# Six in 64 column blocks: exponents formed by ScalarE and TensorE in PSUM instead of by VectorE

**Profiler page.** How to read it: one execution, slowest core, us unless ns; L and a number is a source line. 1 busy time by engine, 2 the same in 40 slices (tenths; PEclk the granted TensorE clock), 3 DMA queues, 4 the chain that set the end, 5 groups by cost and what they waited for, 6 DMA issues and landing times.

```text
span 1357.6 us, 21868 instructions
## 1 busy us (share of the span) xinstructions
PE 1110.5 (82%) x8688; PEld 443.7 (33%) x8688; DVE 1271.7 (94%) x1269; ACT 1121.0 (83%) x1031; POOL 132.3 (10%) x107
## 2 busy tenths in 40 slices
PE   2517677889798888889898888889898888999996
PEld 1502223333333333333333333333333333434332
DVE  6989999999999999999999999999999999989663
ACT  5868898899888988889898998889888897787664
POOL 0010000020000300031000400031000400030021
PEclk8758988999999999999999999999999999999999
DMA  9588786666666665666565665666665664331000
GB/s 248 201 310 298 276 303 231 218 247 227 217 218 213 236 223 213 217 219 234 215 227 210 234 243 207 222 216 243 216 220 216 233 232 169 127 140 63 1 13 5
DMA packets 55031, 278.26 MB, mean 205 GB/s; under 512 B 21136, under 2 KB 21136, under 8 KB 22160
## 3 DMA queue, kind: packets, MB, share of 16 engines
q1 hardware_dynamic: 53616, 272.66, 57.4%
q0 software_dynamic: 1312, 4.20, 1.0%
HBM read 274.74 MB, written 2.10 MB: 204 GB/s over the span
## 4 chain that ended last, share of the span: by engine, by line
DVE 40%; ACT 22%; issue 21%; PE 13%; DMA 2%; DVEq 1%; POOL 0%; SPq 0%; ACTq 0%; POOLq 0%
DVE expo L539 34%; ACT weights L337 16%; PE acc L702 7%; PE dens L714 4%; ACT codes L329 3%; DVE dump L502 2%; DMA adj_buf<-in_adj 2%; PE masked_ps L687 2%; DVE chunk_max L502 1%; ACT codes L297 1%; ACT s_rows L303 1%; ACT sumsT L349 0%; DVE full_sums L551 0%; DVE var L443 0%; PE aux L728 0%
## 5 line engine op out<-in xcount | busy, mean ns | idle before, releaser
L337 ACT ACTIVATE weights<-expo,s_cols 128x1024 f32<-128x1024 f32 (+1 forms) x576 | 600.4, 1053 | 184.1 <-DVE expo L539 173.5
L539 DVE SCALAR_TENSOR_TENSOR expo<-u_rows,v_cols,masked_ps 128x1024 f32<-128x1024 f32 (+1 forms) x576 | 642.3, 1156 | 45.8 <-PE masked_ps L687 45.7
L702 PE MATMUL acc<-weights,ent 128*64 128x512 f32 x2048 | 515.3, 619 | 121.0 <-ACT weights L337 108.4
L502 DVE CUSTOM_DVE_ANT_0 dump<-s_rows,codes 128x2048 uint8<-128x2048 bf16 x256 | 591.1, 2310 | 13.4 <-ACT codes L329 13.4
L329 ACT ACTIVATE codes<-adj_buf 128x2048 fp8e4<-128x2048 int32 x256 | 485.1, 1896 | 20.7 <-DMA adj_buf<-in_adj 20.5
L687 PE MATMUL masked_ps<-shifts,codes 128*128 128x128 bf16 x4096 | 305.7, 221 | 65.4 <-DVE expo L539 49.7
L687 PEld LDWEIGHTS masked_ps<-shifts,codes 128*128 128x128 fp8e4 x4096 | 234.4, 98 | 305.4 <-DVE expo L539 245.9
L714 PE MATMUL dens<-weights,ones 128*32 128x512 f32 x2048 | 276.4, 612 | 0.0
L702 PEld LDWEIGHTS acc<-weights,ent 128*64 128x64 f32 x2048 | 123.6, 137 | 297.5 <-ACT weights L337 148.7
L268 POOL TENSOR_TENSOR h_tile<-h_tile,full_sums 128x512 f32<-128x512 f32 (+1 forms) x9 | 21.1, 2348 | 969.4 <-DVE full_sums L577 969.4
L714 PEld LDWEIGHTS dens<-weights,ones 128*32 128x32 f32 x2048 | 40.6, 109 | 214.6 <-issue 214.6
(11 more groups left out here) (89 smaller groups left out, 236.8 us busy)
## 6 DMA issues: line engine op xcount, KB each, us to landing
adj_buf<-in_adj SPq DMA_DIRECT2D x256, 1024.0 KB, 4.7
ent<-in_L_gnn_entity_embs SPq DMA_DIRECT2D x4, 512.0 KB, 6.8
codes<-in_x SPq DMA_DIRECT2D x4, 512.0 KB, 8.5
x_tile<-in_x POOLq DMA_DIRECT2D x7, 256.0 KB, 5.8
out<-h_tile POOLq DMA_DIRECT2D x7, 256.0 KB, 5.9
x_tile<-in_x POOLq DMA_DIRECT2D x2, 128.0 KB, 4.4
out<-h_tile POOLq DMA_DIRECT2D x2, 128.0 KB, 3.3
a_sb<-in_L_gnn_a SPq DMA_DIRECT2D x2, 0.2 KB, 2.3
```

The lines of the kernel that those rows point to most:

```text
L337: nc.scalar.activation(weights[:, n, cols], expo[:, s % NZ, 0:width(s // NJ)], ACT.Exp, bias=s2_cols[:, s % NJ:s % NJ + 1]).then_inc(weigh ...
L502: dve.tensor_tensor_reduce(out=dump[:, q % 2, :], in0=s2_rows[:, c * CH:(c + 1) * CH], in1=codes[:, code_slot(g, c), k, :].bitcast(U8), sc ...
L539: dve.scalar_tensor_tensor(out=expo[:, s % NZ, 0:w], in0=u_rows[:, g % 2, 0:w], scalar=v_cols[:, j:j + 1], in1=masked_ps[:, s % 2, 0:w], o ...
L702: pe.matmul(acc[odd * F:(odd + 1) * F, h * BANK:(h + 1) * BANK], ent[:, j + odd, 0:F], weights[:, n, cols.start + h * BANK:cols.start + (h ...
```

**Timings so far.**

| | before |
|---|---|
| median of three runs | 1361.43 us |
| the profiled execution: its time | 1359.38 us |
| its span | 1357.6 us |
| VectorE (DVE) busy | 1271.7 us, 94% |
| ScalarE (ACT) busy | 1121.0 us, 83% |
| TensorE (PE) matmuls busy | 1110.5 us, 82% |
| mean DMA rate | 205 GB/s |
| chain that ended last, by engine | DVE 40%, ACT 22%, issue 21%, PE 13% |

**Computes.**

```python
h = jnp.maximum(_layernorm(x, axis=-1), 0.0)          # x: (8192, 64)
Wh, We = h @ W, entity_embs @ W                       # 64 features
scores = (Wh @ a1)[:, None] + (We @ a2)[None, :]      # (8192, 8192)
e = jnp.where(scores > 0, scores, 0.2 * scores)
e = jnp.where(adj > 0, e, -9e15)
attention = softmax(e, axis=1)
h_prime = attention @ entity_embs + h
return x + elu(h_prime)
```

**Change tried.** In the first seven groups, steps 9, 19, 29, 39, 49 and 59 of 64 no longer go through VectorE. For such a step TensorE first writes the PSUM buffer with two 512-column matmuls that open the accumulation (`clear_step`), ScalarE writes Relu(u - v) over it (`make_relu`), TensorE adds the masks onto that, and ScalarE reads the exponential from PSUM, with s2 + v as its bias instead of s2. ScalarE's Relu of step s+2 follows the exponential of step s. VectorE makes two small tables more (`relu_cols`, `exp_cols`). `dump`, the output of the maxima that nobody reads, has one buffer instead of two, and each maximum waits for the one before it.

```diff
+    ON_ACT = (9, 19, 29, 39, 49, 59)
...
-        dump = sb("dump", [P, 2, CH], U8)
+        dump = sb("dump", [P, CH], U8)
...
+        def on_act(s):
+            return s // NJ < NG - 2 and s % NJ in ON_ACT
...
             def make_weights(s):
                 n, cols = weight_slot(s)
-                act.wait_ge(exponent_ready, s + 1)
+                j, w = s % NJ, width(s // NJ)
                 if last_user[s] is not None:
                     act.wait_ge(summed, summed_by[last_user[s]])
-                nc.scalar.activation(weights[:, n, cols], expo[:, s % NZ, 0:width(s // NJ)], ACT.Exp,
-                                     bias=s2_cols[:, s % NJ:s % NJ + 1]).then_inc(weights_ready, 1)
+                if on_act(s):
+                    act.wait_ge(masked, s + 1)
+                    nc.scalar.activation(weights[:, n, cols], masked_ps[:, s % 2, 0:w], ACT.Exp,
+                                         bias=exp_cols[:, j:j + 1]).then_inc(weights_ready, 1)
+                else:
+                    act.wait_ge(exponent_ready, dve_count[s + 1])
+                    nc.scalar.activation(weights[:, n, cols], expo[:, dve_count[s] % NZ, 0:w], ACT.Exp,
+                                         bias=s2_cols[:, j:j + 1]).then_inc(weights_ready, 1)
+
+            def make_relu(s):
+                g, j = s // NJ, s % NJ
+                act.wait_ge(cleared, act_steps.index(s) + 1)
...
+                nc.scalar.activation(masked_ps[:, s % 2, 0:width(g)], u_rows[:, g % 2, 0:width(g)], ACT.Relu,
+                                     bias=relu_cols[:, j:j + 1]).then_inc(relu_ready, 1)
...
                     make_weights(s)
+                    if on_act(s + 2):
+                        make_relu(s + 2)
                     later(s)
...
-                if q >= 2:
-                    dve.wait_ge(maxed, q - 1)
+                if q >= 1:
+                    dve.wait_ge(maxed, q)
...
                 for s in range(steps_by(q - 1), steps_by(q)):
-                    make_exponent(s)
+                    if not on_act(s):
+                        make_exponent(s)
                     later(s)
...
+            def await_buffer(s):
+                if s >= 2 and on_act(s - 2):
+                    pe.wait_ge(weights_ready, s - 1)
+                elif s >= 2:
+                    pe.wait_ge(exponent_ready, dve_count[s - 1])
+
+            def clear_step(s):
+                await_buffer(s)
+                for h in range(HALVES[s // NJ]):
+                    last = pe.matmul(masked_ps[:, s % 2, h * BANK:(h + 1) * BANK], ident_bf[:, :],
+                                     s2_rows[:, 0:BANK], start=True, stop=False)
+                last.then_inc(cleared, 1)
+
             def mask_step(s):
...
-                if s >= 2:
-                    pe.wait_ge(exponent_ready, s - 1)
+                if on_act(s):
+                    pe.wait_ge(relu_ready, act_steps.index(s) + 1)
+                else:
+                    await_buffer(s)
...
-                                     shifts[:, g % 2, k, :], start=True, stop=True)
+                                     shifts[:, g % 2, k, :], start=not on_act(s),
+                                     stop=not on_act(s) or k % FT == FT - 1)
...
             for s in range(0, NS, 2):
                 g, j = s // NJ, s % NJ
+                if on_act(s + 1):
+                    mask_step(s + 1)
                 for n in (s + 2, s + 3):
-                    if n < NS:
+                    if n < NS and on_act(n):
+                        clear_step(n)
+                    elif n < NS:
                         mask_step(n)
                 sum_pair(s)
```

More of the change, by code:

```diff
@@ L76, in graph_attention_kernel @@
         v_cols = sb("v_cols", [P, NJ])
+        relu_cols = sb("relu_cols", [P, NJ])
+        exp_cols = sb("exp_cols", [P, NJ])
         u_cols = sb("u_cols", [P, NT])
@@ L142, in graph_attention_kernel @@
         sums_copied, sums_turned, turn_taken = sem("sums_copied"), sem("sums_turned"), sem("turn_taken")
+        cleared, relu_ready = sem("cleared"), sem("relu_ready")
         bare_ready, full_step, y_ready = sem("bare_ready"), sem("full_step"), sem("y_ready")
@@ L192, in graph_attention_kernel @@
             summed_by.append(count)
+        def on_act(s):
+            return s // NJ < NG - 2 and s % NJ in ON_ACT
+        on_dve = [s for s in range(NS) if not on_act(s)]
+        dve_count = [0]
+        for s in range(NS):
+            dve_count.append(dve_count[-1] + (0 if on_act(s) else 1))
+        act_steps = [s for s in range(NS) if on_act(s)]
         def chunk_of(q):
@@ L333, in make_weights @@
                 n, cols = weight_slot(s)
-                act.wait_ge(exponent_ready, s + 1)
+                j, w = s % NJ, width(s // NJ)
                 if last_user[s] is not None:
                     act.wait_ge(summed, summed_by[last_user[s]])
-                nc.scalar.activation(weights[:, n, cols], expo[:, s % NZ, 0:width(s // NJ)], ACT.Exp,
-                                     bias=s2_cols[:, s % NJ:s % NJ + 1]).then_inc(weights_ready, 1)
+                if on_act(s):
[9 more added lines that the diff above has]
+                act.wait_ge(cleared, act_steps.index(s) + 1)
+                if s == act_steps[0]:
+                    act.wait_ge(consts_ready, 3)
+                nc.scalar.activation(masked_ps[:, s % 2, 0:width(g)], u_rows[:, g % 2, 0:width(g)], ACT.Relu,
+                                     bias=relu_cols[:, j:j + 1]).then_inc(relu_ready, 1)
             def copy_u(g, h):
@@ L485, in make_consts @@
                                   ALU.subtract).then_inc(consts_ready, 1)
+                dve.wait_ge(consts_ready, 1)
+                dve.tensor_scalar(relu_cols[:, :], v_cols[:, :], -1.0, None, ALU.mult).then_inc(consts_ready, 1)
+                dve.tensor_tensor(exp_cols[:, :], s2_cols[:, :], v_cols[:, :], ALU.add).then_inc(consts_ready, 1)
                 dve.tensor_scalar(u_cols[:, :], s1x08[:, :], big[:, 0:1], None, ALU.subtract).then_inc(s1_step, 1)
@@ L499, in take_max @@
                     dve.wait_ge(s2_copied, (c + 1) * CH // GR)
-                if q >= 2:
-                    dve.wait_ge(maxed, q - 1)
-                dve.tensor_tensor_reduce(out=dump[:, q % 2, :], in0=s2_rows[:, c * CH:(c + 1) * CH],
+                if q >= 1:
+                    dve.wait_ge(maxed, q)
+                dve.tensor_tensor_reduce(out=dump[:, :], in0=s2_rows[:, c * CH:(c + 1) * CH],
                                          in1=codes[:, code_slot(g, c), k, :].bitcast(U8), scale=1.0, scalar=LOWEST,
@@ L536, in make_exponent @@
                     dve.wait_ge(u_copied, first_half[g + 1])
-                if s >= NZ:
-                    dve.wait_ge(weights_ready, s - NZ + 1)
-                dve.scalar_tensor_tensor(out=expo[:, s % NZ, 0:w], in0=u_rows[:, g % 2, 0:w],
+                if dve_count[s] >= NZ:
+                    dve.wait_ge(weights_ready, on_dve[dve_count[s] - NZ] + 1)
+                dve.scalar_tensor_tensor(out=expo[:, dve_count[s] % NZ, 0:w], in0=u_rows[:, g % 2, 0:w],
                                          scalar=v_cols[:, j:j + 1], in1=masked_ps[:, s % 2, 0:w],
```

**Outcome.** Run time went down by 1.5%.

The changed kernel takes 1339.99 us in the median of four runs (1339.23 to 1344.37), beside 1360.94 us for the kernel before in its four runs. The ratio is 0.9853, with a 95% interval from 0.9839 to 0.9868: 21 us less.

The account below looks back on a forecast made before the run. The prediction took VectorE to bound the kernel where the change acts. Full steps 14 us, steps without the wait about 5, half-width steps 2, less about 1 for the dump buffer: 20 us saved, so 1341 us, range 1320 to 1357 us.

Parts of the forecast that it names:

- VectorE bounds the middle: From 300 to 600 us VectorE is busy 297.2 of 300 us, ScalarE 260.1 and TensorE 259.1.
- The ceiling: Exponents taken from VectorE: 36 full-width worth 45.8 us, six half-width about 3 us; all kept would give about 1312 us.
- The slack of the codes: Codes lie ready 1.54 us before VectorE's maximum; Relu 1.15, VectorE 1.27 earlier: wait 0.88, 0.39 us kept per full step.
- One step in six goes without the wait: Where VectorE has just added finished sums, ScalarE has time: six times 0.88 us, about 5 us more saved.
- The half-width steps: The six moved steps of half width give 2 us of saving.
- TensorE's two opening matmuls fit into its idle time: At each moved step TensorE gets two short matmuls, which fit into its idle time.
- About 1 us lost at the start: The single dump buffer adds waits among the first maxima, costing about 1 us.
- The sum: All gains less the dump-buffer waits come to 20 us saved, for a time of 1341 us.
- The way in which it could have gone slower: Held PSUM buffer makes masks 1.5 us late at 36 full steps: 54 us lost, about 1395 us; chance of slower 0.08.

**Why the prediction was right.**

The change made the kernel 21 us faster (1360.94 to 1339.99 us), and the prediction was 1341 us. The main cause is that VectorE, which bounded the middle of the kernel (busy 297.2 of 300 us), lost 46.0 us of work (exponents 642.3 to 596.3 us), and that a bit over half of this came back as one wait: the wait for ScalarE's codes in front of VectorE's maxima grew from 13.4 to 37.0 us, because the added Relu stands ahead of the codes in ScalarE's program. With the Relu left out that wait was 12.1 us and the time 1321.42 us. With the Relu moved behind the codes, all work kept, it was 12.9 us (in an execution of 1324.67 us) and the median time 1329.84 us. With a second Relu beside the first it was 75.8 us and the time 1391.57 us.

Point by point:

- **VectorE bounds the middle.** Right. Before, it waited there 4.5 us in 900 us, all of it for masks.
- **The ceiling, about 49 us for 42 exponents at their mean duration.** A little high. The duration of one full exponent is 1273 ns, but successive instructions of VectorE overlap in the trace: a maximum that began at 728.70 us behind two exponents that began at 726.31 us gives 2.39 us for two. By that spacing one exponent less is worth 1.20 us. All 42 were worth 46.0 us of busy time: 42.2 us at the full-width steps (552.5 to 510.3 us) and 3.8 us at the half-width ones (89.8 to 86.0 us), where 45.8 and 3 had been forecast.
- **The slack of the codes, 1.54 us, against an exponent less and a Relu more, leaves a wait of 0.88 us.** The mechanism was right; the size was 0.71 us, in 27 of the 29 waits between 250 and 1150 us. Two terms were too large: the Relu moved the codes by 1.04 us (its start at 729.93, theirs at 730.97) and not by 1.15 us, and VectorE came 1.20 us earlier and not 1.27 us: 1.54 less 1.04 less 1.20 is -0.70 us. So 0.49 us stayed per step and not 0.39 us. Over the 30 steps with such a wait that is 3 us more.
- **One step in six goes without the wait, since VectorE has just added finished sums.** Right: in the six groups of full width none of the waits for codes stood at step 19; at one such step the codes ended at 709.10 us and the maximum began at 709.14 us.
- **The half-width steps, 2 us.** Right. All six stand between VectorE's first and second set of row shifts, and that stage took 115.9 us before (92.6 to 208.5) and 114.2 us after (94.3 to 208.5): 1.7 us less.
- **TensorE's two opening matmuls fit into its idle time.** Right. One took 0.38 us, and VectorE's wait for masks did not grow.
- **About 1 us lost at the start.** Not shown as a cost of the change. The first shifts of rows were made at 92.6 us before and at 94.3 us after; but in the three variants of the changed kernel (Relu left out, behind the codes, doubled), which have the same single dump buffer, they were made at 92.9 to 93.0 us. VectorE's waits for its own last maximum there come to 0.3 us. No run took the single buffer back by itself.
- **The sum.** From its first to its last shifts the kernel after took 1140.1 us (94.3 to 1234.4) and the kernel before 1163.3 us (92.6 to 1255.9): 23.2 us less. The six full-width stages with moved steps gave 22.0 us of it (918.6 to 896.6 us). Counted by steps that is 30 times 0.49 and six times 1.20, 21.9 us. The half-width stage gave 1.7 us, and the one stage without moved steps lost 0.5 us (128.8 to 129.3). Then 1.7 us are lost ahead of the first shifts and 1.4 us behind the last (101.7 to 103.1 us), which leaves 20.1 us, the difference of the spans. The prediction had 20 us from 21 for the steps and 1 lost. The steps gave 2.7 us more than that (23.7), and 3.6 us were lost elsewhere, so a part of its accuracy is luck.
- **The way in which it could have gone slower**, masks 1.5 us late behind each moved step, did not happen: VectorE's wait for masks was 45.7 us before and 43.5 us after. TensorE did wait 39.9 us for the exponentials from PSUM ahead of its masks, but that did not add to VectorE's waits.

**What to carry to other kernels.**

Work taken from the bounding engine is worth only what the engine that feeds it lets through. Before moving work, read from the timeline how long each operand lies ready before the bounding engine takes it, subtract what the moved work adds ahead of the producer and the time by which the bounding engine comes earlier; a negative rest is the wait, and it comes once for each moved piece. Take these times from the starts of successive instructions and not from their durations, which overlap. In this kernel that gives a wait of 0.70 us at a moved step, and 0.71 us were measured. Added work is then better put behind the instruction with the least slack than ahead of it: the same Relu, put behind the codes, gave 10 us more.

**What the runs showed of the hardware that was not expected.**

Four operations of ScalarE on 1024 float32 columns took nearly the same: exponential from SBUF to SBUF 1145 ns, exponential from PSUM to SBUF 1099 ns, Relu from SBUF into PSUM 1100 ns, and, in the kernel with a second Relu, Relu from SBUF to SBUF as uint8 1133 ns. The Trainium skill, in "ScalarE: Activation LUTs", section "Step-by-step: what each stage is for", says that PSUM is the faster destination for ScalarE; these rows agree in direction, by 33 ns between the two Relus, whose output types differ too.

Some maxima of VectorE took 3.04 instead of 2.28 us beside instructions of GpSimd: five before the change and five after it, ten with the Relu left out. In the kernel after, the timeline shows one:

```profile
739.50 0.75 POOL L285 TENSOR_SCALAR h_tile<-h_tile 128x512 f32<-128x512 f32 x1 [16.66 <-ACT neg_tile L385]
...
741.70 1.28 POOL L292 TENSOR_TENSOR h_tile<-h_tile,neg_tile 128x512 f32<-128x512 f32 x1
...
742.09 3.04 DVE L535 CUSTOM_DVE_ANT_0 dump<-s_rows,codes 128x2048 uint8<-128x2048 bf16 x1
...
743.07 2.54 POOL L295 TENSOR_SCALAR h_tile<-h_tile 128x512 f32<-128x512 f32 x1
```

A TENSOR_SCALAR of GpSimd took 0.75 us at 739.50, where the maximum ahead was nearly done, and one of the same shape took 2.54 us beside the long maximum. That maximum also began while another instruction of GpSimd, at 741.70, was running. A slow instruction of GpSimd does not always come with a long maximum: in the same kernel another TENSOR_SCALAR of this shape took 2.57 us from 756.43, beside a maximum of 2.29 us from 756.24. No run isolated it.

TensorE's mean granted clock does not tell which execution of a kernel is fastest. The four executions with the Relu behind the codes took 1324.67, 1329.67, 1330.02 and 1332.06 us at mean granted clocks of 0.971, 0.965, 0.961 and 0.965, and the changed kernel's four ran from 1339.23 us at 0.970 to 1344.37 us at 0.963, so that there the fastest had the highest clock. With the Relu left out the fastest, 1319.46 us, had 0.966, and 1321.37 us had 0.971. With a second Relu the fastest, 1391.19 us, had the lowest clock, 0.941, and the slowest, 1393.72 us, the highest, 0.946.
